# Causal attention steps: values and row sums grouped by four instead of by two, with five exponential tiles

**Profiler page.** How to read it: one execution, slowest core, us unless ns; L and a number is a source line. 1 busy time by engine, 2 the same in 40 slices (tenths; PEclk the granted TensorE clock), 3 DMA queues, 4 the chain that set the end, 5 groups by cost and what they waited for, 6 DMA issues and landing times.

```text
span 1230.6 us, 28817 instructions; the slowest of 8 cores (1218.8 to 1230.6 us)
## 1 busy us (share of the span) xinstructions
PE 1144.3 (93%) x9038; PEld 444.0 (36%) x9038; DVE 699.1 (57%) x1239; ACT 740.6 (60%) x937; POOL 533.1 (43%) x794
## 2 busy tenths in 40 slices
PE   4779988988999999999999999999999989999997
PEld 2334433333333333333333333333333333333343
DVE  6674777765556356445535654457555555455465
ACT  3352233556677677677667556576777757776711
POOL 5623654246146224504612626435718162625352
PEclk9799999999999999999999999999999989999999
DMA  9979657796366357537534655645665573637142
GB/s 281 327 247 295 174 145 165 197 240 143 110 159 187 104 154 199 139 111 186 158 105 117 176 125 181 179 125 149 187 190 133 193 225 110 208 97 239 29 153 86
DMA packets 206760, 206.93 MB, mean 168 GB/s; under 512 B 127251, under 2 KB 171795, under 8 KB 206614
## 3 DMA queue, kind: packets, MB, share of 16 engines
q1 hardware_dynamic: 198560, 200.85, 58.9%
q10 hardware_dynamic: 8054, 4.25, 1.2%
HBM read 117.23 MB, written 66.85 MB: 150 GB/s over the span
## 4 chain that ended last, share of the span: by engine, by line
PE 76%; DVE 9%; issue 6%; DMA 3%; ACT 2%; SPq 2%; POOL 1%; DVEq 0%; ACTq 0%; POOLq 0%
PE PS L1103 48%; PE PS L1022 11%; PE PS L1045 11%; PE PS L1053 5%; DVE BNS L1183 2%; PE PS L1167 1%; DMA ATT<-wte 1%; DVE VST L1265 1%; DMA XC<-x 1%; DVE PT L1290 1%; DVE QKS L1254 1%; DVE XC L1239 1%; ACT PT L1394 1%; SPq L954 1%; DVE XN L1212 1%
## 5 line engine op out<-in xcount | busy, mean ns | idle before, releaser
L1394 ACT ACTIVATE PT<-PS,MB 128x1024 bf16<-128x1024 f32 (+3 forms) x428 | 401.5, 989 | 147.0 <-PE PS L1022 146.3
L867 POOL TENSOR_TENSOR SQ<-QKS 128x256 bf16<-128x256 bf16 x256 | 166.2, 672 | 237.2 <-DVE QKS L1254 200.5
L1103 PE MATMUL PS<-XT,WQKV 128*128 128x512 bf16 x1024 | 243.8, 384 | 6.5 <-DVE QKS L1254 4.2
L1103 PE MATMUL PS<-WF,XT 128*128 128x512 bf16 x1024 | 247.2, 386 | 2.7 <-DVE VST L1265 1.2
L1394 ACT ACTIVATE ATT<-PS,MB 128x1024 bf16<-128x1024 f32 x212 | 193.8, 965 | 65.1 <-PE PS L1022 64.8
L881 POOL TENSOR_TENSOR OTT<-OS,RR 128x256 bf16<-128x256 f32 x124 | 89.4, 742 | 321.4 <-ACT RR L1405 321.4
L1022 PE MATMUL PS<-ATT 64*128 64x512 bf16 (+3 forms) x1280 | 182.0, 353 | 4.4 <-ACT PT L1394 3.3
L837 POOL TENSOR_TENSOR XC<-XC,BF 128x256 f32<-128x256 f32 x192 | 137.2, 747 | 58.2 <-DVE XN L1212 58.2
L1103 PEld LDWEIGHTS PS<-XT,WQKV 128*128 128x128 bf16 x1024 | 92.3, 98 | 138.8 <-issue 44.5
L1103 PEld LDWEIGHTS PS<-WF,XT 128*128 128x128 bf16 x1024 | 92.7, 99 | 135.0 <-issue 43.0
L1103 PE MATMUL PS<-WQKV,XT 128*128 128x512 bf16 x512 | 123.7, 381 | 8.2 <-DVE VST L1265 7.0
(11 more groups left out here) (107 smaller groups left out, 1072.8 us busy)
## 6 DMA issues: line engine op xcount, KB each, us to landing
XC<-x SPq DMA_DIRECT2D x30, 512.0 KB, 7.0
x1d<-XC SPq DMA_DIRECT2D x30, 512.0 KB, 5.1
XC<-x1d SPq DMA_DIRECT2D x18, 512.0 KB, 7.1
out<-XC SPq DMA_DIRECT2D x18, 512.0 KB, 3.4
ATT<-qd SPq DMA_DIRECT2D x64, 128.0 KB, 4.0
ATT<-kd SPq DMA_DIRECT2D x16, 512.0 KB, 5.4
ATT<-vd SPq DMA_DIRECT2D x16, 512.0 KB, 6.3
od<-OTT SPq DMA_DIRECT2D x62, 128.0 KB, 2.8
```

Source lines behind the costliest of these rows:

```text
L867: i = e.tensor_tensor(SQ[:, m % 8, f], q[:, f], q[:, f], ALU.mult)
L1103: m = e.matmul(sbank(en), a, b, start=(dc == 0), stop=(dc == DCN - 1))
L1394: e.activation(ptile(k)[:, 2 * m:2 * m + 2, off:512], PS[:, S_BANK + 2 * m:S_BANK + 2 * m + 2, off:512], AF.Exp, bias=MB[:, u // HPN, hp % ...
```

**Old kernel.**

- median of 3 runs: 1230.12 us (1226.62 to 1232.6)
- profiled execution, its span on the slowest core: 1230.6 us
- spans of the eight cores in it: 1218.8 to 1230.6 us
- TensorE busy: 1144.3 us, 93%
- ScalarE busy: 740.6 us, 60%
- VectorE busy: 699.1 us, 57%
- GpSimd busy: 533.1 us, 43%

**Reference program.**

```python
x = x + 0.5 * ffn(layernorm(x))     # shared product + expert product, gated by softmax / top 2, + bias
x = x + attn(layernorm(x))
x = x + 0.5 * ffn(layernorm(x))

def attn(x):                        # 16 heads of 64, causal
    q, k, v = (heads(x @ W.T + b) for W, b in ((Wq, bq), (Wk, bk), (Wv, bv)))
    att = softmax(where(causal, q @ k.T * 0.125, -inf))
    return (att @ v) @ Wp.T + bp
```

**Modification.** The values and row sums of a unit's steps no longer follow by twos (and singly at the unit's end) but by fours; a unit of 2 or 6 steps leaves a last group of two, placed behind the second step of the next unit. Steps 4 and 0 of a unit carry a group of four otherwise. For this there are five tiles of exponentials instead of three (`PU` is new), and the program's scratch for descriptors is set to 4096 bytes. The end of a unit (`oe`) and the loads of later units follow the new places of the groups. The numbers of matmuls and exponentials stay.

```diff
-LAG = 2
+LAG = 4
+NPT = 5
...
 def valued(k):
-    if k >= NQUAD:
-        return [k - LAG]
-    m = k - START[QUADS[k][4]]
-    if m < 2:
-        return [k - LAG] if k >= LAG else []
-    return [] if m % 2 else [k - LAG, k - LAG + 1]
+    u = QUADS[k][4] if k < NQUAD else NUNIT
+    m = k - START[u]
+    before = START[u] - START[u - 1] if u else 0
+    if m == 4 or m == 0 and before and before % 4 == 0:
+        return list(range(k - 4, k))
+    if m == 1 and before % 4 == 2:
+        return [k - 3, k - 2]
+    return []
 
 def scalar_work(k):
     w = sum(250 + 1.68 * n for n in step_cols(k)) if k < NQUAD else 0
-    return w + 1230 * is_end(k - LAG - 1)
+    return w + 1230 * is_end(k - 3)
...
-        while loaded < NUNIT and START[loaded + 1] <= avail and START[PRED[loaded] + 1] <= max(0, k - LAG):
+        while loaded < NUNIT and START[loaded + 1] <= avail and PRED[loaded] < ended:
...
         out.append(("qd", k))
-        v = k - LAG
-        if is_end(v):
-            out.append(("oe", QUADS[v][4]))
-            ends.append(QUADS[v][4])
         if is_diag(k - 1):
             out.append(("mk", k - 1))
+        if valued(k) and is_end(valued(k)[-1]):
+            out.append(("oe", ended))
+            ends.append(ended)
+            ended += 1
...
-                free = NQUAD <= k < NQUAD + LAG or k < avail and (hold < 0 or k < before)
+                free = k == NQUAD or k < avail and (hold < 0 or k < before)
...
-    nc = bass.Bass("TRN2", target_bir_lowering=False)
+    nc = bass.Bass("TRN2", target_bir_lowering=False, dynamic_dma_scratch_size=4096)
...
         PT = sb("PT", [128, 2, 4, 512], BF16)
+        PU = sb("PU", [128, 2, 4, 512], BF16)
...
         def ptile(k):
-            if k % 3 < 2:
-                return PT[:, k % 3, :, :]
+            b = k % NPT
+            if b < 4:
+                return (PT, PU)[b // 2][:, b % 2, :, :]
             return ATT[:, RING:RING + 2048].rearrange("p (a f) -> p a f", a=4)
...
-                        if k > LAG:
-                            e.wait_ge(p_pv, k - LAG)
+                        if k >= NPT:
+                            e.wait_ge(p_pv, k - NPT + 1)
```

More of the change, by code:

```diff
@@ L336, in make_order @@
     out = []
-    k = avail = before = loaded = 0
+    k = avail = before = loaded = ended = 0
     stored = set()
@@ L360, in step @@
     def step():
-        nonlocal k, elapsed, need
+        nonlocal k, elapsed, need, ended
         out.append(("qd", k))
-        v = k - LAG
-        if is_end(v):
-            out.append(("oe", QUADS[v][4]))
-            ends.append(QUADS[v][4])
         if is_diag(k - 1):
             out.append(("mk", k - 1))
+        if valued(k) and is_end(valued(k)[-1]):
+            out.append(("oe", ended))
+            ends.append(ended)
+            ended += 1
         elapsed = tensor_work(k) + min(max(0, elapsed - need), 500)
```

**Outcome.** New time over old: 1.0542, so slower.

The changed kernel takes 1298.3 us (median of 4 runs, 1293.38 to 1313.65) against 1230.89 us before. The ratio is 1.0542, with a 95% interval of 1.0505 to 1.058: 5.4% slower, far outside the forecast range of 1215 to 1236 us. Runs in which the cores of one die had a lower granted clock than the others, like the one of 1313.65 us, are left out of every ratio here, though not of the medians in us. The profiled execution has a span of 1293.7 us on its slowest core, 63.1 us more than before.

The account below looks back on a forecast made before the run. The prediction took TensorE to bound the kernel in attention. From 1230.89 us it took off 6.4 us for shorter groups and added 1 us for mask waits, expecting 1225 us, between 1215 and 1236.

Parts of the forecast that it names:

- TensorE sets the pace: Attention stretches: TensorE busy 97.95 and 98.53 of 100 us, so only its own matmul time or waits could give time back.
- The size of a group: Values and row sums: a group of four takes 2.73 us instead of 2.82 or 2.83, if inner steps cost 0.66 us.
- The 6 us: Values and row sums over 16 units of each kind: shorter groups gain 6.4 us, nearly all on the path.
- ScalarE has a quarter of its time to spare: Exponentials in attention: a burst of over 3 us outlasts ScalarE's two exponentials, but its spare time absorbs that; no cost added.
- The masks: Diagonal step ending a group of four: its mask must be ready after some 2.5 us; 1 us more of waits.
- worst case: Diagonal groups: bursts idle ScalarE, VectorE's masks come late, TensorE waits, steps slip; 1239 us; chance 0.22 of over 0.5% slower.

**Why the prediction was wrong.**

**The main cause.** The values and sums were not only work, they were also what TensorE did while ScalarE and VectorE caught up. Put together by fours, the same matmuls stand in fewer places, and at others TensorE now waits. Scores wait 38.2 us for ScalarE's exponentials where they waited 3.9 us. Products wait 27.2 us for VectorE to empty a shared PSUM bank, 58 times, directly behind a unit's row-sum product and the scores, where before a step's or two steps' values stood between. Edits show both waits to be the loss: with half of the exponentials left out the changed kernel fell from 1298.3 to 1248.25 us, while the same edit took only 11 us from the kernel before; with the row-sum product in a bank that the projections don't use it fell to 1277.68 us; with both to 1226.89 us, 7.9 us above the kernel before with half of its exponentials. In ratios to the kernel before, the two single edits give back 4.0% and 1.5%, together 5.5%, and the two at once 5.6%, of which 0.9% is what fewer exponentials give the kernel before too. So they act side by side, and of the 5.4% that the change cost 0.7% is left with both.

**Why the scores wait: shown in part.** With the groups of four put into the order of the kernel before, lost cover is shown: before the last step of each unit of eight, where 1.4 us of values had stood, all 16 places wait, 18.2 of 37.7 us, and none did before.

In the changed kernel the waits stand elsewhere, and for half of them another reason is at hand, in how the program that lays out the order counts. Behind a unit of four or eight steps the row-sum product now comes one step earlier, before the second step's scores. So do ScalarE's two functions for it (0.60 and 0.63 us). `scalar_work` still counts their 1230 ns one step later, at the third step (`is_end(k - 3)` in the diff), so the third step's scores are placed without room for them. They wait at 23 of the 30 such places, 19.8 of the 38.2 us. Where the row-sum product kept its place, behind units of two or six steps, the third step never waits (18 places). With the fours in the old order the third steps wait 1.7 us in all. The program also carries up to 500 ns over to the next step when TensorE had more to do than a step needs, and at the same third steps it carries all 500. How the 19.8 us split between the two isn't shown: no run counted the functions at the second step or carried over nothing. So this record shows what groups of four cost with this order, and not that they must cost it.

**"TensorE sets the pace": right, and misread.** It was busy for 98% of the attention stretches. From that the prediction took that only TensorE's own time counts. But 98% busy was the work of an order in which nearly every wait was covered, and the change took cover away without adding any work. Of the 63.1 us by which the span grew, TensorE's busy time has 3.3 us.

**The size of a group: right.** The forecast was 2.73 us for a group of four against 2.82 us for two pairs; the trace has 2.70 us. The 6 us that this should bring can't be seen in the total: busy time rose from 1144.3 to 1147.6 us. Lower clock is a part of the reason: its mean on the slowest core is 0.979 after and 0.982 before, worth at most some 5 us at full clock (an estimate: 1293.7 x 0.021 - 1230.6 x 0.018). In one place, after two waits at the end of attention, the granted clock is half of full speed, its 1.2 GHz level, for the better part of a group of four (the last numbers of a row are the granted clock, DMA share and GB/s):

```profile
1153.00:1157.00 4.00, 2.06 (x11) 0.66 (x9) 0.98 (x4) 2.72 (x4) 0.00 (x0) 0.99 1.00 401
1157.00:1160.40 3.40, 3.40 (x34) 1.45 (x36) 0.00 (x0) 1.55 (x2) 0.00 (x0) 0.50 0.41 157
```

TensorE was busy for only 2.06 of the 4 us ahead of it. That group took 4.3 us instead of 2.70. The Trainium skill, page "TensorE: Matmul & The Clock Gate", section "What's actually happening", says that the throttled clock is the default and activity releases it; the two rows agree, 0.99 in the half-idle stretch and 0.50 right behind it.

**"ScalarE has a quarter of its time to spare": the step that failed.** With this sentence the prediction put the bursts' effect on ScalarE at nothing, and its sum had no wait but 1 us for masks. The measured price was 34.3 us more of scores waiting for exponentials, and 27.2 us of products waiting for VectorE, of which the sum had no term at all. The share was right and didn't help, because ScalarE can't work ahead. A step's scores fill four PSUM banks, the values and sums take one each, and the projections share the last two; so at most one step waits for ScalarE, 2.1 us of exponentials. The Trainium skill, page "PSUM — Partial Sum Buffer", section "PSUM: the matmul accumulator", gives eight banks for each partition; that is what this kernel's own layout adds up to. A group of four with its scores keeps TensorE for 3.2 us, longer than that, and ScalarE runs dry. ScalarE's timeline at the group of 2.70 us has its two exponentials done at 572.85, and the next ones at 574.29 with 1.45 us of idle time before them, waiting for the scores:

```profile
570.73 2.12 ACT L1399 ACTIVATE PT<-PS,MB 128x1024 bf16<-128x1024 f32 x2 [0.68 <-PE PS L1027]
...
574.29 1.11 ACT L1399 ACTIVATE PU<-PS,MB 128x1024 bf16<-128x1024 f32 x1 [1.45 <-PE PS L1027]
```

The time lost so can't be made up: when the program was let carry up to 5000 ns of a group's surplus over to the next steps, in place of 500, the kernel became slower still, 1322.26 us, with 68.0 us of waits for exponentials. Five tiles of exponentials don't help in this either, since the tiles were never what ScalarE waited for: the kernel before with five tiles and groups of two took 1228.37 and 1225.51 us.

**The masks: wrong sign.** The forecast added 1 us for masks and named late masks in its worst case. Values waited 10.8 us for masks before and 3.1 us after: behind three other steps' values the mask is ready. The worst case, 1239 us, had the idle ScalarE in it but charged it at a fraction of its price.

**The places: not seen.** The prediction counted matmuls and took the order around them as given. The new order moves scores and products too, and a load: one wait for attention outputs is in all five kernels with that order (10.5 to 12.1 us), and in none with the old. With both edits, 7.9 us above the kernel before with half of its exponentials, that wait is 12.1 us and the scores still wait 15.2 us more than there, while waits for masks and for VectorE are 8 and 9 us shorter. With the fours put into the old order, everything else at its place, the kernel took 1269.14 us. So 3.1% is lost even so, with 37.7 us and 23.1 us of the same two waits, and the new order costs about 29 us on top. How that splits isn't settled: the new order with groups of two took 1327.46 us, mostly for waits of its own (32.2 us for masks), so the two parts of the change can't be priced one by one.

**What to carry to other kernels.**

When an engine is 98% busy because work of several kinds is interleaved, a piece of work has two worths: its own time, and the waits of others that it covers. Before gathering small pieces into larger ones, list what stands between each producer and consumer afterwards, and compare it with the time that the other engine needs (with the fours in the old order, 1.9 us of exponentials against three products of 0.2 us). If a program lays out the order by estimates, move every estimate with the work that it stands for: here the row sums' 1230 ns stayed a step behind, and half of the waits for exponentials stood there. Deeper buffering helps only where the buffer was what limited the run-ahead; here it was the PSUM banks ahead of ScalarE, not the SBUF tiles behind it.

**What the runs showed of the hardware.**

A group of two steps' values cost as much as two singles (1.41 against 2 x 0.71 us), so the going back and forth between the 128-row products and the narrow tiles is cheap: an inner step of a group takes 0.65 us, the last 0.75 us. The change could win 0.1 us for each group of four and no more. And in the one place looked at, waits of 1.33 and 0.61 us were followed by 3.4 us at half clock, and the group of four there took 4.3 us in place of 2.70: there the waits cost more than their own length.
